# Attention of the third layer: three rounded products for the scores of six batches, with the folded keys split beforehand

## The chip, the cores and the metric

The kernel runs on one core of a Trainium2 chip, on the engines TensorE (PE), VectorE (DVE), ScalarE (ACT), GpSimd (POOL) and on the DMA queues that SyncE (SP) issues. The metric is the time of one execution on the device in microseconds (us); lower is better. Of a kernel three runs are shown with their median, and one more execution is taken with the hardware profiler.

## The reference

Four layers follow one another on `x` (8 batches, 256 rows, 256 wide) with a context of 64 rows for each batch. The last one, which the change touches, is two rounds of attention and a feed-forward part (MLP), each on a normalised `x` with a residual:

```python
h = _layer_norm(x, ln1_scale, ln1_offset)
x = res + _cross_attention(h, xf_1, ...)      # 16 heads of 128, 64 keys and one bias key
h = _layer_norm(x, ln2_scale, ln2_offset)
x = res + _cross_attention(h, xf_2, ...)
h = _layer_norm(x, ln_mlp_scale, ln_mlp_offset)
h = gelu(h @ w_fc1 + b_fc1) @ w_fc2 + b_fc2
```

In an attention `logits = qh @ kh.T / sqrt(128)` for each head, then a softmax over 65 keys, then the weighted values and an output projection.

## The kernel before

Rows of `x` stand in `xr` as 16 tiles of 128 rows (two for each batch). Ahead of each of the two attentions a stage works head by head and folds the query weights into the keys and the output weights into the values: `g3` holds for every batch the folded keys of all 16 heads (two halves of the width by 128 partitions, 1024 columns for 16 heads of 64 keys), `v3` the folded values. So a tile's scores are the normalised tile times `g3` of its batch: 1024 columns, in two PSUM banks.

`attend(a)` is the attention itself, for `a` of 0 and 1. It runs over batches `i` and the two tiles `k` of a batch; a step named (i, k + 2) is a tile further on. I number tiles by n = 2i + k, 0 to 15. Each engine has its own fixed order, and semaphores (`wait`) join them:

- PE, in `batch`: `scores` of tile n + 2; `turn` of tile n (eight transposes of its weights); `turn_normed` of tile n + 3 (two transposes of the normalised rows, into bank 6 of PSUM); `rows_out` of tile n (sixteen passes over `v3`).
- DVE: `stats` of n + 4; `shifted` of n + 2, which is a maximum over each head (L2040), a small operation here called the floor (L2042, 16 columns) and the shift out of PSUM into `p3` (L2043); `normed` of n + 4 (L2032); `inverse` of n + 2, a sum (L2050) and a reciprocal (L2051); `residual` of n (L2056).
- ACT: `copied` of n (the transposed weights); `normed` of n + 3 (bank 6 into `hT`); `weights` of n + 2 (the exponential, in place in `p3`).
- POOL: `bias` of n (row of `xr` plus a vector into the buffer `xb3`, L2359); `root3` of n + 4 (one column, L2131); `weights` of n + 2 (`p3` times the reciprocal into `pn3`, L2353).

A tile's `turn` comes two steps of PE after its `scores`. Matrix products of plain floats run on PE as two instructions each, so a tile's four products of scores (two column halves by two halves of the width) are eight in the trace.

In the second attention, from batch 4 on, `feed` puts first steps of the MLP into the same loops: on DVE `mlp_stats` and `mlp_normed`, on POOL `mlp_root`, then from a tile later `mlp_up_low` (L2283, the low part of a quarter of the first MLP weights, `wa_low`), on PE `mlp_turn` (two transposes into bank 6), on ACT `mlp_columns` (bank 6 into `xc3`) ahead of the exponential, and copies of weights behind it.

The MLP already works with rounded floats (type fp32r, here "rounded"): an operand is split into a high part, rounded, and a low part, the rest, and a product is the sum of three, high by high, high by low and low by high (`PARTS`).

Buffers overlap on purpose: `hT` and `xb3` lie in `cT`, which has been split by then.

Of the kernel before, what the change touches and what calls it, by code (L numbers as in the profile page):

```python
# [69 lines left out]
BUNS = 3  # L70

KEYS3 = H3 * SC


CONST = dict(ident=(0, P), quarter=(128, 4), parity=(132, 2), half=(134, 2), minus_half=(136, 1))
# [72 lines left out]
def build(nc, io, out):  # L148
    ctx = ExitStack()
    with ctx:  # L150
# [7 lines left out]


        xr = sb("xr", [P, NQ, D])  # L160
        cT = sb("cT", [P, KT, C])
        cst = sb("cst", [P, NCONST])
        vec = sb("vec", [P, NVEC])
# [117 lines left out]


        late = ExitStack()
        g3 = sb("g3", [P, KT, B, KEYS3], where=late)
        v3 = sb("v3", [P, B, HP, D], where=late)
        hn = [sb(f"hn{t}", [P, D], where=late) for t in range(2)]
        st3 = sb("st3", [P, 6], where=late)
# [1 line left out]
        mx3 = [sb(f"mx3_{t}", [P, H3], where=late) for t in range(2)]  # L289
        sm3 = [sb(f"sm3_{t}", [P, H3], where=late) for t in range(2)]  # L290
        hT = [cT[:, t, 0:KT * P].rearrange("p (k n) -> p k n", k=KT) for t in range(2)]
        xb3 = [cT[:, t, KT * P:KT * P + D] for t in range(2)]
        pT3 = [sb("pT3_0", [P, 4, P], where=late)]
        sb("beside_l2", [P, 72], where=late)
        bun_m3 = sb("bun_m3", [P, KT * F + FT * D], where=late)
# [106 lines left out]


        E3 = tallies("attn_pe", own_pe, normed=2, scores=2, turned_a=2, turned_b=2, out=2)
        D3t = tallies("attn_dve", own_dve, stats=2, mean=2, eps=2, normed=2, max=2, floor=2, shifted=2, sum=2, inverse=2, rows=2)
        A3 = tallies("attn_act", own_act, normed=2, weights=2, copied_a=2, copied_b=2)
        G3 = tallies("attn_pool", own_pool, root=2, bias=2, weights=2)

        def attn_end(t, a):
            return t.end((a + 1) * B)  # L410
# [226 lines left out]
        def _(pe):  # L637
# [514 lines left out]
            def attend(a):  # L1152


                def wait(t, i, k):
                    pe.wait_ge(t.sem, t.at(i, k + a * B * t.per))

                def turn_normed(i, k, first=False):
                    wait(D3t["normed"], i, k)
                    wait(A3["normed"], i, k - 1)  # L1160
                    if first:
                        for t in (DH["out"], AH["out"]):
                            pe.wait_ge(t.sem, t.end((a + 1) * H3))
                    else:
                        for move, tile in feed(a, i, k - 4) if k >= 4 else feed(a, i - 1, k - 2):
                            if move == "T":
                                pe.wait_ge(AM[1]["xc"].sem, AM[1]["xc"].at(0, tile))
                    for kt in range(KT):
                        last = tr(ps[:, 6, kt * P:(kt + 1) * P], hn[k % 2][:, kt * P:(kt + 1) * P], ident)
                    last.then_inc(E3["normed"].sem, 1)  # L1170

                def scores(i, k):
                    t, b = k % 2, i + k // 2
                    wait(A3["normed"], i, k)
                    wait(D3t["shifted"], i, k - 2)
                    for c in range(2):
                        for kt in range(KT):
                            last = mm(ps[:, 2 * t + c, :], hT[t][:, kt, :], g3[:, kt, bass.ds(b, 1), c * 512:(c + 1) * 512],  # L1178
                                      start=kt == 0, stop=kt == KT - 1)
                    last.then_inc(E3["scores"].sem, 1)  # L1180

                def turn(i, k):
                    t = k % 2
                    wait(G3["weights"], i, k)
                    p = pn3[t][:, :, :].rearrange("p h k -> p (h k)")
                    for half, name in ((0, "a"), (1, "b")):
                        wait(A3[f"copied_{name}"], i, k - 1)
                        for n in range(4):
                            blk = 4 * half + n
                            last = tr(ps[:, 4 + half, n * P:(n + 1) * P], p[:, blk * P:(blk + 1) * P], ident)  # L1190
                        last.then_inc(E3[f"turned_{name}"].sem, 1)

                def rows_out(i, k, half):
                    o = ps[:, 7, 0:D]
                    wait(A3["copied_" + "ab"[half]], i, k)
                    if half == 0:
                        wait(D3t["rows"], i, k - 1)
                    for n in range(4):
                        last = mm(o, pT3[half][:, n, :], v3[:, bass.ds(i, 1), 4 * half + n, :], start=half == 0 and n == 0,  # L1199
                                  stop=half == 1 and n == 3)  # L1200
                    if half:
                        last.then_inc(E3["out"].sem, 1)

                def batch(i, left=NQ):
                    for k in range(2):
                        if k + 2 < left:
                            scores(i, k + 2)
                        turn(i, k)
                        if k + 3 < left:
                            turn_normed(i, k + 3)  # L1210
                        rows_out(i, k, 0)
                        rows_out(i, k, 1)
                        for move, tile in feed(a, i, k):
                            if move == "T":
                                if k + 3 < left:
                                    wait(A3["normed"], i, k + 3)
                                mlp_turn(0, tile, bank=6)

                pe.wait_ge(D2["rows"].sem, D2["rows"].end(NQ))
                scores(0, 0)  # L1220
                turn_normed(0, 2, first=True)
                pe.wait_ge(DH["small"].sem, DH["small"].end(a + 1))
                scores(0, 1)
                for i in range(B - 2):
                    batch(i)
                batch(B - 2, left=4)
                batch(B - 1, left=2)
# [12 lines left out]
        def _(act):  # L1240
# [342 lines left out]
            def attend(a):  # L1583
# [3 lines left out]
                def normed(i, k):  # L1587
                    wait(E3["normed"], i, k)
                    wait(E3["scores"], i, k - 2)
                    copy(hT[k % 2][:, :, :], ps[:, 6, 0:D].rearrange("p (k n) -> p k n", k=KT)).then_inc(A3["normed"].sem, 1)  # L1590

                def weights(i, k):
                    wait(D3t["shifted"], i, k)
                    exp(p3[k % 2][:, :, :], p3[k % 2][:, :, :], scale=SCALE3).then_inc(A3["weights"].sem, 1)

                def copied(i, k):
                    wait(E3["out"], i, k - 1)
# [5 lines left out]
                def batch(i, left=NQ, first=False):  # L1603
                    for k in range(2):
# [7 lines left out]
                                mlp_columns(0, t, bank=6)  # L1612
                        if k + 2 < left:
                            weights(i, k + 2)
                        if a == 0 and i == B - 2:
                            rounded(H3, k)
                        for move, n in feed(a, i, k):
# [9 lines left out]

                normed(0, 2)
                weights(0, 0)
                batch(0, first=True)  # L1630
                for i in range(1, B - 2):
                    batch(i)
# [13 lines left out]
        def _(dve):  # L1646
# [362 lines left out]
            def attend(a):  # L2009
# [36 lines left out]
                def inverse(i, k):  # L2046
# [3 lines left out]
                    own3("sum", i, k, v.tensor_reduce(sm3[t][:, :], p3[t][:, :, :], X, ALU.add))  # L2050
                    v.reciprocal(sm3[t][:, :], sm3[t][:, :]).then_inc(D3t["inverse"].sem, 1)  # L2051

                def residual(i, k):
                    wait(E3["out"], i, k)
                    wait(G3["bias"], i, k)
                    v.tensor_tensor(rows(i, k), ps[:, 7, 0:D], xb3[k % 2], ALU.add).then_inc(D3t["rows"].sem, 1)  # L2056

                def batch(i, left=NQ):
                    for k in range(2):
                        if k + 4 < left:  # L2060
                            stats(i, k + 4)
                        if k + 2 < left:
                            shifted(i, k + 2)
                        for move, t in feed(a, i, k):
                            if move == "T":
                                mlp_normed(0, t)
                        if k + 4 < left:
                            normed(i, k + 4)
                        if k + 2 < left:
                            inverse(i, k + 2)  # L2070
                        residual(i, k)
                        if a == 0 and (i, k) == (B - 3, 1):
                            dve.wait_ge(dma_ln, 32)
                            head_columns(H3)
                        for move, t in feed(a, i, k):
                            if move == "N":
                                mlp_stats(0, t)
# [39 lines left out]
        def _(pool):  # L2117
# [223 lines left out]
            def attend(a):  # L2341
# [12 lines left out]
                                    ).then_inc(G3["weights"].sem, 1)  # L2354

                def bias(i, k):
                    wait(D3t["rows"], i, k - 2)
                    settle(pool)
                    g.tensor_tensor(xb3[k % 2], xq(i, k), vs3[:, :], ALU.add).then_inc(G3["bias"].sem, 1)  # L2359

                def batch(i, left=NQ):
                    for k in range(2):
# [2 lines left out]
                            root3(i, k + 4)  # L2365
                        if k + 2 < left:
                            weights(i, k + 2)
                        if a == 0 and (i, k) in ((B - 2, 1), (B - 1, 0)):
                            low(H3, 1 - k)
                        for move, t in feed(a, i, k):  # L2370
# [26 lines left out]
                for k in range(2):  # L2397
                    root3(0, k + 2)
                    weights(0, k)
                for i in range(B - 2):  # L2400
                    batch(i)
                batch(B - 2, left=4)
# [85 lines left out]
```

## Time and profile before

| | us |
|---|---|
| median of three runs (1110.98 to 1113.6) | 1111.76 |
| profiled execution, its own time | 1112.76 |
| its span, first to last instruction | 1110.9 |
| PE busy in the span | 1042.6 (94%) |
| DVE, ACT, POOL busy | 727.4, 603.7, 446.8 |

The attentions lie from 644 to 780 us and from 874 to 1015 us; ahead of each stands its stage of heads, behind the second the MLP. Shares of busy time are means over all stages. What a stage is limited by is read from its own stretch: from the order of the instructions on each engine and from what ended the idle time ahead of them, which the timeline gives in brackets as the idle time and the engine that released the instruction.

### The profile page before, as it was taken

The page shows a single profiled execution, that of the slowest core. Times are in us where ns is not written, and L with a number is a line of the kernel's source. Part 1 is how long each engine was busy: PE and PEld are TensorE (multiplying, and loading weights), DVE is VectorE, ACT ScalarE, POOL GpSimd, SP SyncE. Part 2 cuts the span into 40 slices and gives each one's busy share as a digit, 9 for nine tenths or more (in the row PEclk, how much of TensorE's full clock was granted, in tenths as well). Part 3 has the DMA queues.
Part 4 walks back from the last instruction along what each step waited for, and adds up shares of the span by engine and source line. Part 5 has one row for each costly group of instructions (what it writes and reads, how often), then busy time and mean ns, then how long its engine had stood idle before and what let it go on. Part 6 is the DMA issues. An engine that isn't in the chain of part 4 may idle for free.

```text
span 1110.9 us, 18504 instructions
## 1 busy us (share of the span) xinstructions
PE 1042.6 (94%) x6532; PEld 763.4 (69%) x6532; DVE 727.4 (65%) x1494; ACT 603.7 (54%) x1114; POOL 446.8 (40%) x430
## 2 busy tenths in 40 slices
PE   6889889799999879999999999999999999999998
PEld 4767766456665546777678856667788666667887
DVE  5868884566767552356488877665789676673553
ACT  3667774466665664556378733223687532345543
POOL 3778784633331031112034524333345244356341
PEclk9989999999999999999999999999999999999999
DMA  8010002643332101100022200000232100000000
GB/s 303 7 31 2 2 16 81 185 123 94 94 94 67 51 27 38 66 2 20 16 73 94 88 28 1 1 1 1 77 96 77 76 1 1 1 1 1 20 29 29
DMA packets 37153, 55.95 MB, mean 50 GB/s; under 512 B 12551, under 2 KB 29511, under 8 KB 34759
## 3 DMA queue, kind: packets, MB, share of 16 engines
q1 hardware_dynamic: 34998, 54.25, 15.5%
q8 instruction: 53, 0.87, 0.3%
q10 hardware_dynamic: 2064, 0.52, 0.2%
q14 instruction: 38, 0.30, 0.1%
HBM read 45.34 MB, written 9.18 MB: 49 GB/s over the span
## 4 chain that ended last, share of the span: by engine, by line
PE 72%; POOL 8%; DVE 7%; issue 5%; ACT 4%; SPq 1%; DMA 1%; ACTq 0%; POOLq 0%; DVEq 0%
PE ps L1199 9%; PE ps L911 8%; PE ps L1085 8%; PE ps L1178 7%; PE ps L981 5%; PE ps L1096 4%; PE ps L1106 4%; PE ps L862 4%; PE ps L760 4%; POOL p L2165 3%; PE ps L829 3%; PE ps L982 3%; PE ps L843 2%; ACT pT L1242 2%; PE ps L881 1%
## 5 line engine op out<-in xcount | busy, mean ns | idle before, releaser
L1242 ACT ACTIVATE pT<-ps 128x512 f32<-128x512 f32 (+1 forms) x144 | 74.1, 558 | 152.9 <-PE ps L1190 119.2
L1781 DVE TENSOR_REDUCE nm<-ps 128x1 f32<-128x320 f32 x256 | 114.3, 486 | 54.3 <-PE ps L829 52.1
L1199 PE MATMUL ps<-v,pT 128*128 128x256 f32 x512 | 120.4, 389 | 7.0 <-DVE xr L2056 3.8
L2353 POOL TENSOR_TENSOR pn<-p,sm 128x1024 f32<-128x1024 f32 x32 | 60.9, 1902 | 151.6 <-DVE sm L2051 151.6
L2295 POOL TENSOR_TENSOR wl<-bun_m,wh 128x512 fp32r<-128x512 f32 x64 | 80.5, 1261 | 100.4 <-ACT wh L1242 100.4
L1178 PE MATMUL ps<-g,cT 128*128 128x512 f32 x256 | 114.8, 592 | 0.0
L1199 PEld LDWEIGHTS ps<-v,pT 128*128 128x128 f32 x512 | 95.8, 192 | 26.1 <-ACT pT L1242 11.9
L981 PE MATMUL ps<-wb,hid_high 128*128 128x512 f32 x256 | 97.0, 416 | 0.0
L1245 ACT ACTIVATE pT<-ps 128x512 f32<-128x512 f32 x160 | 85.3, 607 | 16.3 <-PE ps L843 16.1
L1245 ACT ACTIVATE p<-p 128x1024 f32<-128x1024 f32 (+1 forms) x64 | 68.4, 1070 | 41.5 <-DVE p L2043 39.9
L1178 PEld LDWEIGHTS ps<-g,cT 128*128 128x128 f32 x256 | 48.2, 190 | 48.1 <-issue 46.9
L829 PE MATMUL ps<-ks,qs 97*128 97x320 bf16 x256 | 69.4, 305 | 9.9 <-DVE nm L1781 6.5
L1866 DVE TENSOR_TENSOR hid_low<-hidf,hid_high 128x512 fp32r<-128x512 f32 x64 | 47.5, 743 | 43.4 <-ACT hid_high L1242 43.2
L982 PE MATMUL ps<-wb,hid_low 128*128 128x256 f32 x256 | 71.7, 280 | 0.0
L1451 ACT ACTIVATE hidf<-ps,vec 128x512 f32<-128x512 f32 x64 | 44.1, 689 | 44.5 <-PE ps L911 44.2
L2165 POOL TENSOR_TENSOR p<-p,mx 128x1024 f32<-128x1024 f32 x32 | 60.9, 1903 | 14.1 <-DVE mx L1716 14.1
L2311 POOL TENSOR_TENSOR xbm<-xr,row 128x256 f32<-128x256 f32 x32 | 23.4, 735 | 99.4 <-DVE xr L1893 92.3
L2050 DVE TENSOR_REDUCE sm<-p 128x16 f32<-128x1040 f32 x32 | 39.6, 1236 | 35.2 <-ACT p L1245 35.2
L2040 DVE TENSOR_REDUCE mx<-ps 128x16 f32<-128x1024 f32 x32 | 39.1, 1221 | 31.9 <-PE ps L1178 31.9
L981 PEld LDWEIGHTS ps<-wb,hid_high 128*128 128x128 f32 x256 | 48.1, 188 | 14.4 <-issue 4.8
L2131 POOL TENSOR_TENSOR mv<-mv,cst 128x1 f32<-128x1 f32 x48 | 27.3, 569 | 61.9 <-DVE mv L1726 33.0
L829 PEld LDWEIGHTS ps<-ks,qs 97*128 97x128 bf16 x256 | 22.6, 97 | 42.2 <-DVE nm L1781 22.0
(235 smaller groups left out, 2630.7 us busy)
## 6 DMA issues: line engine op xcount, KB each, us to landing
bun_m<-in_heads SPq DMA_DIRECT2D x32, 515.0 KB, 3.5
ks<-k_parts SPq DMA_DIRECT2D x48, 160.0 KB
qs<-q_parts SPq DMA_DIRECT2D x48, 128.0 KB
q_parts<-qp SPq DMA_DIRECT2D x8, 384.0 KB, 3.3
k_parts<-kp SPq DMA_DIRECT2D x8, 384.0 KB, 3.2
w<-in_w SPq DMA_DIRECT2D x2, 1024.0 KB, 4.8
xr<-in_x SPq DMA_DIRECT2D x1, 2048.0 KB, 16.0
out<-xr SPq DMA_DIRECT2D x16, 128.0 KB, 1.7
```

The lines of the kernel that those rows point to most:

```text
L829: mm(ps[:, u % 2, 0:KEYS1], qs1[i % 3][0:MASK_ROW + 1, h, t * P:(t + 1) * P], ks1[i % 3][0:MASK_ROW + 1, h, :], start=True, stop=True).the ...
L911: last = mm(ps[:, f % 2, :], w["wa"][a][:, kt, f * P:(f + 1) * P], w["x"][i % 2][b][:, kt, :], start=n == 0 and kt == 0, stop=n == len(PAR ...
L981: mm(ps[:, 2 + t, :], high, w["wb"][:, f, :, :].rearrange("p c d -> p (c d)"), start=f == 0, stop=False)
L982: last = mm(ps[:, 2 + t, 0:D], low, w["wb"][:, f, 0, :], start=False, stop=f == FT - 1)
L1085: last = mm(ps[:, bank, :], head_weights(m, a)["w" + name[0]][:, kt, :], cp3[b][:, kt, :], start=n == 0 and kt == 0, stop=n == len(PARTS) ...
L1178: last = mm(ps[:, 2 * t + c, :], hT[t][:, kt, :], g3[:, kt, bass.ds(b, 1), c * 512:(c + 1) * 512], start=kt == 0, stop=kt == KT - 1)
L1199: last = mm(o, pT3[half][:, n, :], v3[:, bass.ds(i, 1), 4 * half + n, :], start=half == 0 and n == 0, stop=half == 1 and n == 3)
L1242: return nc.scalar.activation(o, x, ACT.Identity, bias=bias, scale=scale)
L1245: return nc.scalar.activation(o, x, ACT.Exp, bias=bias, scale=scale)
L1781: v.tensor_reduce(nm1[i % 2][:, t, h:h + 1], ps[:, u % 2, 0:KEYS1], X, ALU.max, negate=True).then_inc(D1t["maxima"].sem, 1)
L2165: g.tensor_tensor(p, p, mx0[u][:, :].unsqueeze(2).broadcast_to([P, H0 // 2, SC]), ALU.subtract).then_inc(G0s["shifted"].sem, 1)
L2295: g.tensor_tensor(wl3[m % 2][:, cols], bun[m % BUNS][:, cols], wh3[m % 2][:, cols].bitcast(F32), ALU.subtract).then_inc(GH["low"].sem, 1)
```

## The change

Scores of tiles of batches 2 to 7 become three products of rounded floats, twelve instructions with 512 columns in place of eight. Both operands have to be split:

- The folded keys of a batch b, 1024 columns for each half `kt` of the width. `g_high` on ACT rounds them into the place of batch b - 2, whose scores are over (`gs3` lies over `g3`); `g_low` on POOL subtracts that from the keys in place. One half is split in a step of a tile: in step (i, k) half 1 - k of batch i + k + 2, so batches 2 to 7 take twelve steps of `g_high` and `g_low` in each attention, one ahead of the loop and eleven in it, to (5, 0). On ACT `g_high` stands behind the exponential, on POOL `g_low` behind `weights` and ahead of what `feed` gives.
- The normalised rows. ACT's `normed` writes the high part into `hs3` (over `cT`), and DVE's new `normed_low` subtracts it from bank 6 of PSUM. It stands between `normed` of n + 4 and `inverse` of n + 2. PE waits for it ahead of `scores`, ahead of the next `turn_normed`, and ahead of `mlp_turn`.
- The low part of `hs3` takes the place of `xb3`, so the bias is added to `xr` in place, after the row's normalisation.

```diff
+PARTS3 = 2
...
+        hs3 = sb("hs3", [P, 2, 2, KT, P], F32R, where=over_c)
...
+        gs3 = sb("gs3", [P, KT, B, KEYS3], F32R, where=late)
...
+        def in_parts(t, a, b, k):
+            return t.at(a * (B - PARTS3) + b - PARTS3, k)
...
 def turn_normed(i, k, first=False):
                     wait(A3["normed"], i, k - 1)
+                    if i + (k - 1) // 2 >= PARTS3:
+                        pe.wait_ge(D3t["normed_low"].sem, in_parts(D3t["normed_low"], a, i + (k - 1) // 2, (k - 1) % 2))
...
 def scores(i, k):
                     wait(D3t["shifted"], i, k - 2)
-                    for c in range(2):
+                    if b >= PARTS3:
+                        pe.wait_ge(D3t["normed_low"].sem, in_parts(D3t["normed_low"], a, b, t))
+                        pe.wait_ge(G3["g_low"].sem, in_parts(G3["g_low"], a, b, KT - 1))
+                        for c in range(2):
+                            for n, (p, q) in enumerate(PARTS):
+                                for kt in range(KT):
+                                    last = mm(ps[:, 2 * t + c, :], hs3[:, t, p, kt, :], gs3[:, kt, b if q else b - PARTS3, c * 512:(c + 1) * 512],
+                                              start=n == 0 and kt == 0, stop=n == len(PARTS) - 1 and kt == KT - 1)
+                    for c in range(0 if b >= PARTS3 else 2):
...
                                     wait(A3["normed"], i, k + 3)
+                                    pe.wait_ge(D3t["normed_low"].sem, in_parts(D3t["normed_low"], a, i + (k + 3) // 2, (k + 3) % 2))
                                 mlp_turn(0, tile, bank=6)
...
+                    o = hs3[:, k % 2, 0, :, :] if i + k // 2 >= PARTS3 else hT[k % 2][:, :, :]
+                    copy(o, ps[:, 6, 0:D].rearrange("p (k n) -> p k n", k=KT)).then_inc(A3["normed"].sem, 1)
...
+                def g_high(b, kt):
+                    wait(E3["scores"], b - PARTS3, 1)
+                    copy(gs3[:, kt, b - PARTS3, :], g3[:, kt, b, :]).then_inc(A3["g_high"].sem, 1)
...
                             weights(i, k + 2)
+                        if i + k + PARTS3 < B:
+                            g_high(i + k + PARTS3, 1 - k)
...
+                g_high(PARTS3, 0)
                 batch(0, first=True)
...
+                def normed_low(i, k):
+                    t = k % 2
+                    wait(A3["normed"], i, k)
+                    v.tensor_tensor(hs3[:, t, 1, :, :], ps[:, 6, 0:D].rearrange("p (k n) -> p k n", k=KT),
+                                    hs3[:, t, 0, :, :].bitcast(F32), ALU.subtract).then_inc(D3t["normed_low"].sem, 1)
...
-                    v.tensor_tensor(rows(i, k), ps[:, 7, 0:D], xb3[k % 2], ALU.add).then_inc(D3t["rows"].sem, 1)
+                    v.tensor_tensor(rows(i, k), ps[:, 7, 0:D], rows(i, k), ALU.add).then_inc(D3t["rows"].sem, 1)
...
                             normed(i, k + 4)
+                        if k + 3 < left and i + (k + 3) // 2 >= PARTS3:
+                            normed_low(i, k + 3)
...
 def bias(i, k):
-                    wait(D3t["rows"], i, k - 2)
+                    wait(D3t["normed"], i, k)
                     settle(pool)
-                    g.tensor_tensor(xb3[k % 2], xq(i, k), vs3[:, :], ALU.add).then_inc(G3["bias"].sem, 1)
+                    g.tensor_tensor(xq(i, k), xq(i, k), vs3[:, :], ALU.add).then_inc(G3["bias"].sem, 1)
+
+                def g_low(b, kt):
+                    pool.wait_ge(A3["g_high"].sem, in_parts(A3["g_high"], a, b, kt))
+                    g.tensor_tensor(gs3[:, kt, b, :], g3[:, kt, b, :], gs3[:, kt, b - PARTS3, :].bitcast(F32), ALU.subtract
+                                    ).then_inc(G3["g_low"].sem, 1)
...
                             weights(i, k + 2)
+                        if i + k + PARTS3 < B:
+                            g_low(i + k + PARTS3, 1 - k)
...
                     weights(0, k)
+                g_low(PARTS3, 0)
```

## Rows read from the trace of the kernel before

**Rows 1.** The page's first line: span of the profiled execution.

```profile
span 1110.9 us, 18504 instructions
```

**Rows 2.** Busy time by stretch: length, PE, PEld, DVE, ACT, POOL, clock, DMA, GB/s.

```profile
680.00:750.00 70.00, 69.18 (x289) 47.01 (x288) 44.73 (x84) 20.51 (x35) 26.97 (x27) 1.00 0.00 1
```

**Rows 3.** Timeline, PE, scores of tile 10: start us, us, engine, line, operation, out<-in, count.

```profile
719.81 3.60 PE L1178 MATMUL ps<-g,cT 128*128 128x512 f32 x8
723.24 1.04 PE L1190 MATMUL ps<-cst,pn 128*128 128x128 f32 x8
```

**Rows 4.** Timeline, DVE, tile 10 from its maximum; in brackets idle time and releaser.

```profile
723.44 1.22 DVE L2040 TENSOR_REDUCE mx<-ps 128x16 f32<-128x1024 f32 x1 [1.89 <-PE ps L1178]
724.70 0.18 DVE L2042 TENSOR_SCALAR p<-mx 128x16 f32<-128x16 f32 x1
724.92 1.22 DVE L2043 TENSOR_TENSOR p<-ps,p 128x1024 f32<-128x1024 f32 x1
726.06 0.40 DVE L2032 TENSOR_SCALAR hn<-xr,mv 128x255 f32<-128x255 f32 x1
727.28 1.24 DVE L2050 TENSOR_REDUCE sm<-p 128x16 f32<-128x1040 f32 x1 [0.82 <-ACT p L1245]
```

**Rows 5.** Timeline, POOL: weights of tile 10, then bias and root.

```profile
728.88 1.90 POOL L2353 TENSOR_TENSOR pn<-p,sm 128x1024 f32<-128x1024 f32 x1 [5.24 <-DVE sm L2051]
730.74 0.72 POOL L2359 TENSOR_TENSOR cT<-xr,vs 128x256 f32<-128x256 f32 x1
731.42 0.55 POOL L2131 TENSOR_TENSOR mv<-mv,cst 128x1 f32<-128x1 f32 x1
```

**Rows 6.** Timeline, second attention with the MLP's steps: its transpose, then the sum.

```profile
975.49 0.41 PE L896 MATMUL ps<-cst,hnm 128*128 128x128 f32 x2 [0.46 <-issue]
977.74 1.24 DVE L2050 TENSOR_REDUCE sm<-p 128x16 f32<-128x1040 f32 x1 [2.02 <-ACT p L1245]
```

**Rows 7.** Timeline, PE, MLP: first of 48 rounded products, and what follows the last.

```profile
1085.04 0.62 PE L911 MATMUL ps<-xp_high,wa_high 128*128 128x512 f32 x2
1095.95 0.39 PE L981 MATMUL ps<-wb,hid_high 128*128 128x512 f32 x1
```

**Rows 8.** Groups by line and shape: count, busy us, mean ns, idle before: copy, residual.

```profile
L1242 ACT ACTIVATE cp_high<-cT 128x1024 fp32r<-128x1024 f32 x1 | 1.1, 1061 | 0.0
L2056 DVE TENSOR_TENSOR xr<-ps,cT 128x256 f32<-128x256 f32 x32 | 11.8, 369 | 20.2 <-PE ps L1199 14.2 <-POOL cT L2359 6.0
```

**Rows 9.** POOL's operations of this width: one line's ns min/median/max, one group.

```profile
L2278 POOL TENSOR_TENSOR xp_low<-xc,xp_high x4: 2352/2396/2412, 1004.9 to 1077.9; 128x1024 fp32r<-128x1024 f32 x4
L2174 POOL CAST pc<-tc 128x1024 bf16<-128x1024 f32 x1 | 1.0, 1037 | 0.0
```

**Rows 10.** Timeline, second attention: a floor on DVE, and POOL beside it.

```profile
972.50 1.27 POOL L2283 TENSOR_TENSOR wa_low<-bun_m,wa_high 128x512 fp32r<-128x512 f32 x1
973.11 0.70 DVE L2042 TENSOR_SCALAR p<-mx 128x16 f32<-128x16 f32 x1
973.73 0.72 POOL L2359 TENSOR_TENSOR cT<-xr,vs 128x256 f32<-128x256 f32 x1
```

**Rows 11.** Timeline, POOL's weights of single tiles, a first floor, scores of tile 14.

```profile
659.88 1.90 POOL L2353 TENSOR_TENSOR pn<-p,sm 128x1024 f32<-128x1024 f32 x1 [3.96 <-DVE sm L2051]
661.73 0.18 DVE L2042 TENSOR_SCALAR p<-mx 128x16 f32<-128x16 f32 x1
753.16 3.17 PE L1178 MATMUL ps<-g,cT 128*128 128x512 f32 x7
753.89 1.90 POOL L2353 TENSOR_TENSOR pn<-p,sm 128x1024 f32<-128x1024 f32 x1 [5.25 <-DVE sm L2051]
889.71 1.90 POOL L2353 TENSOR_TENSOR pn<-p,sm 128x1024 f32<-128x1024 f32 x1 [3.96 <-DVE sm L2051]
958.71 1.90 POOL L2353 TENSOR_TENSOR pn<-p,sm 128x1024 f32<-128x1024 f32 x1 [5.25 <-DVE sm L2051]
988.55 1.90 POOL L2353 TENSOR_TENSOR pn<-p,sm 128x1024 f32<-128x1024 f32 x1 [4.37 <-DVE sm L2051]
```

More of the change, by code:

```diff
@@ L160, in build @@
         xr = sb("xr", [P, NQ, D])
+        over_c = ExitStack()
+        hs3 = sb("hs3", [P, 2, 2, KT, P], F32R, where=over_c)
+        over_c.close()
         cT = sb("cT", [P, KT, C])
@@ L283, in build @@
         late = ExitStack()
-        g3 = sb("g3", [P, KT, B, KEYS3], where=late)
+        over_g = ExitStack()
+        g3 = sb("g3", [P, KT, B, KEYS3], where=over_g)
+        over_g.close()
+        gs3 = sb("gs3", [P, KT, B, KEYS3], F32R, where=late)
         v3 = sb("v3", [P, B, HP, D], where=late)
@@ L291, in build @@
         hT = [cT[:, t, 0:KT * P].rearrange("p (k n) -> p k n", k=KT) for t in range(2)]
-        xb3 = [cT[:, t, KT * P:KT * P + D] for t in range(2)]
         pT3 = [sb("pT3_0", [P, 4, P], where=late)]
@@ L404, in build @@
         E3 = tallies("attn_pe", own_pe, normed=2, scores=2, turned_a=2, turned_b=2, out=2)
-        D3t = tallies("attn_dve", own_dve, stats=2, mean=2, eps=2, normed=2, max=2, floor=2, shifted=2, sum=2, inverse=2, rows=2)
-        A3 = tallies("attn_act", own_act, normed=2, weights=2, copied_a=2, copied_b=2)
-        G3 = tallies("attn_pool", own_pool, root=2, bias=2, weights=2)
+        D3t = tallies("attn_dve", own_dve, normed_low=2, stats=2, mean=2, eps=2, normed=2, max=2, floor=2, shifted=2, sum=2, inverse=2, rows=2)
+        A3 = tallies("attn_act", own_act, g_high=KT, normed=2, weights=2, copied_a=2, copied_b=2)
+        G3 = tallies("attn_pool", own_pool, g_low=KT, root=2, bias=2, weights=2)
+        def in_parts(t, a, b, k):
+            return t.at(a * (B - PARTS3) + b - PARTS3, k)
         def attn_end(t, a):
@@ L1175, in scores @@
                     wait(D3t["shifted"], i, k - 2)
-                    for c in range(2):
+                    if b >= PARTS3:
[7 more added lines that the diff above has]
+                    for c in range(0 if b >= PARTS3 else 2):
                         for kt in range(KT):
-                            last = mm(ps[:, 2 * t + c, :], hT[t][:, kt, :], g3[:, kt, bass.ds(b, 1), c * 512:(c + 1) * 512],
+                            last = mm(ps[:, 2 * t + c, :], hT[t][:, kt, :], g3[:, kt, b, c * 512:(c + 1) * 512],
                                       start=kt == 0, stop=kt == KT - 1)
@@ L1589, in normed @@
                     wait(E3["scores"], i, k - 2)
-                    copy(hT[k % 2][:, :, :], ps[:, 6, 0:D].rearrange("p (k n) -> p k n", k=KT)).then_inc(A3["normed"].sem, 1)
+                    o = hs3[:, k % 2, 0, :, :] if i + k // 2 >= PARTS3 else hT[k % 2][:, :, :]
+                    copy(o, ps[:, 6, 0:D].rearrange("p (k n) -> p k n", k=KT)).then_inc(A3["normed"].sem, 1)
                 def weights(i, k):
```

## The prediction

> **What bounds the kernel now.** The profile's cores and page come first: the span is 1110.9 us [rows 1], the profiled execution took 1112.76 us, so 1.86 us lie around the span, and the median of the three timed runs is 1111.76 us, 1.00 us below the profiled one. Then the busy time by stretch [rows 2]: between 680 and 750 us, well inside the first attention, PE works 69.18 of 70 us at the full granted clock, DVE 44.73, ACT 20.51, POOL 26.97. So a tile there costs what PE needs. Call T(n) the start of POOL's `weights` of tile n. From T(10) to T(13) of the first attention, 728.88 to 753.89 [rows 5, 11], three tiles take 25.01 us: **8.34 us a tile**. Last the timelines of one tile. The reader is to see the order on DVE: maximum, floor, shifted, normalisation, a wait for ACT's exponential, sum, reciprocal; before the maximum DVE stood idle 1.89 us for PE [rows 4]. POOL then does `weights`, bias, root, and had waited 5.24 us before that [rows 5]. A product of `weights` is used by PE more than a tile later, so the long chain through DVE and POOL costs nothing today; only its throughput could.
>
> **PE's part.** One tile's scores run from 719.81 to 723.24 [rows 3], eight passes in 3.43 us. A product of two rounded parts with 512 columns is there in the MLP: 48 between 1085.04 and 1095.95 [rows 7], 0.227 us each with its weight load beside it. Twelve of them make 2.73 us, so a tile saves **0.70 us** on PE. Tiles of batches 2 to 7 are 12 in an attention, 24 in all: 16.8 us if PE still set the pace, at 7.64 us a tile. Whether it does is decided by the other three engines.
>
> **ACT's part.** 12 copies of 128x1024 for each attention (`g_high`): 1.06 us by the copy of the same shape [rows 8]. ACT is busy 20.51 of 70 us [rows 2], and the copy is queued behind the exponential, when ACT has nothing to do until the next transposes. The queue behind it holds `copied` of the next tile. I cost it at nothing; without that cover it would be 1.06 us a tile. The copies of `hT` change their address alone.
>
> **DVE's part.** `normed_low`, 256 columns, one operand in PSUM: 0.37 us by the residual [rows 8]. It stands between normalisation and sum. The normalisation ends at 726.46 and the sum waits until 727.28 for the exponential [rows 4], 0.82 us, so 0.37 fits. If the normalisation is late, it shows: then sum, reciprocal and residual are queued behind it. PE's new waits for it hold up everything on PE; in an undisturbed tile it would be done before PE has finished the tile ahead.
>
> **POOL's part.** 12 subtractions of 128x1024 into rounded floats for each attention (`g_low`). The same shape and types took 2352 to 2412 ns, four times in the last phase [rows 9]. From below the only bound of this width is a one-operand cast, 1.04 us [rows 9], and `weights` itself at 1.90 [rows 5]. I take 2.35, since two operands of equal shape and the type are the same. By the Trainium skill, GPSIMD Engine Reference, section 3.1, a two-operand operation costs about 2.6 cycles an element; that makes an estimate of 2.2 us, and the sum below would be 3.6 us less. The trace's 2.35 decides. The bias into `xr` in place keeps its 0.72 us and its place in the queue, and its new wait (for the row's normalisation) was over long before. No DMA is moved or added, and SP's queue is untouched.
>
> **Where the subtraction bites.** It is issued right behind `weights`, ahead of the next bias and root. First, the root behind it is late, and DVE's normalisation waits for that. Second, and worse, the **floor**. A floor takes 0.18 us [rows 4], but 0.70 when POOL was in the middle of an operation: it began at 973.11 while POOL ran `wa_low` from 972.50 to 973.77, and ended at 973.81, 0.04 behind POOL's end, although another POOL operation had been issued at 973.73 [rows 10]. So a floor that meets a running POOL operation ends with it. The Trainium skill, SBUF — State Buffer, section Who interferes with whom, has the rule for this: a VectorE tensor_scalar in its two-port mode and a GpSimd operation exclude one another for the whole instruction. The trace agrees in that floor, and the rule speaks against this change; without it the sum would be the first rival's.
>
> Where will the floor meet the subtraction? The subtraction runs from T + 1.86 (730.74 less 728.88, rows 5) to T + 4.21. Paced by PE, a tile's floor comes 4.18 us before the next T (724.70 and 728.88 [rows 4, 5]). With a period of 7.64 that is T + 3.46, in the middle. It stays held, and the loop from one `weights` to the next is: 1.86 to the subtraction's start, 2.35 for it, 0.04 to the floor's end, 0.04 to shifted (724.88 to 724.92), 2.36 from there to the sum (727.28), 1.60 to `weights` (728.88) [rows 4, 5]: **8.25 us**. At that period the floor would come unheld at T + 4.07, still before T + 4.21: the state keeps itself. So nearly the whole 0.70 us is given back.
>
> **First attention.** The twelve subtractions stand behind T(1) to T(12). T(1) is 659.88 [rows 11]; T(13) becomes 659.88 + 12 x 8.25 = 758.88 against 753.89, 4.99 late, because DVE used to run ahead in the first tiles and now can't. From there PE is pressed again. In the new order `normed_low` ends, and scores of tile 14 start, about 2.0 us before T(13) (shifted start + 1.14 + 0.40 + 0.37 + 0.04, and T is 3.96 after the shifted start [rows 4, 5, 8]): 756.9 against 753.16 [rows 11], 3.7 late. Two tiles of cheaper scores give back 1.4. **+2.3 us.**
>
> **Second attention.** T(1) 889.71, T(10) 958.71 [rows 11]. Nine periods bring T(10) to 963.96. Then the MLP's first steps are fed in. Before, PE waited there already: the MLP's transpose (975.49) came 0.46 us after PE was free [rows 6]. Its new wait for `normed_low` closes a longer loop: `weights` 1.86, subtraction 2.31 to the next start, MLP root 0.52 and `wa_low` 1.23 (the durations 0.55 and 1.27 less some 0.03 by which the next starts ahead of an end), bias 0.68, root 0.55, 0.04, normalisation 0.31 to 0.40, `normed_low` 0.37, 0.04, from the MLP's transpose to the sum 2.25, 1.60 to `weights` [rows 4 to 6, 8 to 10]: 11.75 us. Two tiles have that (T(11) to T(13)); T(10) to T(11) has no `wa_low`, 10.53. T(13) becomes 963.96 + 10.53 + 2 x 11.75 = 997.99 against 988.55 [rows 11]: 9.44 late. I leave what follows as it was, since it has no subtraction and is held by the same ring of transpose, exponential and sum. **+9.4 us.**
>
> **Sum:** +11.7 us. Against the profiled execution 1112.76 gives 1124.5; 1.00 below it, like the median before, is **1123.5 us**. A microsecond on the subtraction is 24 on the sum: at 2.41 it is 1.4 more.
>
> **Rivals.** (1) The floor isn't held, or gets in ahead of the subtraction; then the loop runs through the root: 1.86 + 2.31 + 0.68 + 0.55 + 0.04 + 0.31 to 0.40 + 0.37 + 1.60, 7.7 to 7.8 us. First attention 12 x 0.5 less, second 9 x 0.5 less: sum +1.2, **1113 us**, no change. For it: the floor at 661.73, 0.05 us before `weights` of 659.88 ended, kept its 0.18 [rows 11]. Against it: that was T + 1.85, with DVE never waiting and without the residual (0.36 [rows 8]) that later tiles have ahead of it; theirs come at T + 2.1 or later, when the subtraction runs. 12%. (2) **Faster:** the subtraction is short. From 1.77 us down the sum is below -2.2 us (11.7 + 2.2 over 24 is 0.58); at 1.74 PE takes over; at the cast's 1.04 the first attention saves 12 x 0.70, the second 7 x 0.70 up to T(10), and the fed tiles lose 0.3 (9.22 + 2 x 10.44 against 29.84): 13.0 less, **1099 us**. Against it: every two-operand row of this width is 1.90 or more. 12%. (3) The products don't run in one pass: at the 0.43 us of today's pass twelve take 5.1 us, 24 x 1.7 us more, **1153 us**. Rows 7 speak against it. 2%. (4) The floor misses the gap and waits through the bias too, 0.72 us in up to 21 tiles: **1138 us**; the floor of rows 10 didn't. 5%.
>
> **How the numbers follow.** My forecast has 69%: 1116 to 1128 with the subtraction between 2.1 and 2.45 us and some error in the tails. The range goes down to rival 1 and the upper edge of rival 2, so 1109 to 1128. About 0.2% is what a measurement of this kernel can tell from no change: below 1109.5 is 12% of rival 2 and 2% of unnamed causes, 14%; within it rival 1, 12%; slower 74%.
>
> **What would show it.** In the profile after: scores of 2.7 us where PE isn't waiting; T to T of 8.2 to 8.3 us from tile 1 to 13 in both attentions; floors near 2 us long ending with the subtraction; PE idle for `normed_low` ahead of scores; fed tiles near 11.7 us. Floors of 0.18 us, or a subtraction well under 2 us, would prove me wrong, and a period of 7.64 us would say that PE still sets the pace.

## The result, and the profile after

The median of the changed kernel is **1123.67 us** (four runs, 1119.99 to 1128.9) against 1111.37 (four runs, 1108.02 to 1113.6): a ratio of 1.0119, 95% interval 1.0089 to 1.015. It is slower by 1.2%, and 0.2 us from the number on record. That it came so near is partly luck, since the four runs lie 9 us apart. The profiled execution took 1123.19 us.

The page's first line, and then the busy time of the stretch of [rows 2] (length, PE, PEld, DVE, ACT, POOL, granted clock, DMA share, GB/s), of after:

```profile
span 1121.3 us, 18802 instructions
```

```profile
680.00:750.00 70.00, 66.11 (x321) 53.04 (x320) 62.11 (x95) 29.09 (x42) 44.37 (x35) 1.00 0.00 1
```

In [rows 2] PE was busy for 69.18 of these 70 us; now it has gaps, at the full clock, and DVE went from 44.73 to 62.11. Of these 17.4 us more, 3.8 are `normed_low` and 12.6 are floors, which do no more than before: a held instruction counts as busy. The groups of instructions between 690 and 740 us show it, six floors of 16 columns with 10.6 us; the next two rows are the whole run's floors and subtractions (minimum, median and maximum in ns).

```profile
L2071 DVE TENSOR_SCALAR p<-mx 128x16 f32<-128x16 f32 x6 | 10.6, 1769 | 0.2
```

```profile
L2071 DVE TENSOR_SCALAR p<-mx x32: 181/1750/2075, 649.0 to 1010.3; 128x16 f32<-128x16 f32 x32
...
L2400 POOL TENSOR_TENSOR gs<-g,gs x24: 2340/2350/2378, 661.4 to 990.1; 128x1024 fp32r<-128x1024 f32 x24
```

One tile in the timeline of after, POOL, DVE and PE in turn (start, duration, engine, line, operation; in brackets the idle time ahead and its releaser). It answers to [rows 3 to 5]:

```profile
708.20 1.90 POOL L2390 TENSOR_TENSOR pn<-p,sm 128x1024 f32<-128x1024 f32 x1 [2.85 <-DVE sm L2080]
710.06 2.35 POOL L2400 TENSOR_TENSOR gs<-g,gs 128x1024 fp32r<-128x1024 f32 x1
...
716.45 1.90 POOL L2390 TENSOR_TENSOR pn<-p,sm 128x1024 f32<-128x1024 f32 x1 [2.85 <-DVE sm L2080]
...
709.39 1.22 DVE L2069 TENSOR_REDUCE mx<-ps 128x16 f32<-128x1024 f32 x1 [0.19 <-PE ps L1194]
710.65 1.80 DVE L2071 TENSOR_SCALAR p<-mx 128x16 f32<-128x16 f32 x1
712.48 1.23 DVE L2072 TENSOR_TENSOR p<-ps,p 128x1024 f32<-128x1024 f32 x1
713.64 0.41 DVE L2061 TENSOR_SCALAR hn<-xr,mv 128x255 f32<-128x255 f32 x1
713.97 0.42 DVE L2085 TENSOR_TENSOR hs<-ps,hs 128x256 fp32r<-128x256 f32 x1
714.85 1.24 DVE L2079 TENSOR_REDUCE sm<-p 128x16 f32<-128x1040 f32 x1 [0.46 <-ACT p L1266]
...
714.64 3.01 PE L1194 MATMUL ps<-gs,hs 128*128 128x512 f32 x12 [0.38 <-DVE hs L2085]
```

The subtraction runs from 710.06 to 712.41. The floor starts at 710.65 and ends at 712.45, 0.04 behind it. Everything after it is a chain without room: shifted, exponential, sum, `weights` at 716.45, 8.25 us after the one before. PE, which set the pace, now waits 0.38 us for `normed_low` ahead of the scores. Note that no bracket names the lock: the floor has no idle time ahead of it, it is only long.

### The profile page after: what moved, and what is told of

It reads as the page before. It is cut to its first block, busy times and chain, and to the rows that moved or that the text cites. A ratio compares the mean times of both kernels' runs of the same rounds, so it can differ in the third digit from the quotient of the medians.

```text
span 1121.3 us, 18802 instructions
## 1 busy us (share of the span) xinstructions
PE 1034.4 (92%) x6628; PEld 781.0 (70%) x6628; DVE 768.8 (69%) x1518; ACT 626.9 (56%) x1138; POOL 503.0 (45%) x454
## 4 chain that ended last, share of the span: by engine, by line
PE 55%; POOL 15%; issue 14%; DVE 8%; ACT 3%; SPq 2%; DMA 2%; POOLq 0%; ACTq 0%; DVEq 0%
PE ps L921 8%; PE ps L1095 8%; PE ps L991 5%; PE ps L1106 4%; PE ps L1116 4%; PE ps L872 4%; POOL pn L2390 3%; POOL p L2202 3%; PE ps L839 3%; PE ps L770 3%; PE ps L992 3%; PE ps L853 2%; POOL mv L2168 2%; POOL xr L2396 2%; POOL gs L2400 1%
## 5 line engine op out<-in xcount | busy, mean ns | idle before, releaser
L1194 PE MATMUL ps<-gs,hs 128*128 128x512 f32 x288 | 74.1, 407 | 9.8 <-DVE hs L2085 9.8
L1194 PEld LDWEIGHTS ps<-gs,hs 128*128 128x128 f32 x288 | 53.9, 194 | 28.0 <-issue 17.4
L2400 POOL TENSOR_TENSOR gs<-g,gs 128x1024 fp32r<-128x1024 f32 x24 | 56.5, 2352 | 0.0
```

Of the source, the lines that this page charges most:

```text
L1194: last = mm(ps[:, 2 * t + c, :], hs3[:, t, p, kt, :], gs3[:, kt, b if q else b - PARTS3, c * 512:(c + 1) * 512], start=n == 0 and kt == 0, ...
```

## The experiments

All are edits of the changed kernel. The kernel before ran beside each set: median 1110.40 us for the first four kernels below, 1111.91 for the others. "Plain" is the usual T to T away from the ends of the first attention, "fed" T(11) to T(12) and T(12) to T(13) of the second, "attentions" the two stretches from T(0) to T(15) together, less the same 236.80 us of before. All three are from the timelines.

| kernel | plain us | fed us | attentions us | median us | ratio to before, 95% |
|---|---|---|---|---|---|
| before | 8.34 | 9.21, 9.21 | 0 | | 1 |
| after | 8.25 | 12.17, 11.93 | +12.5 | 1123.67 | 1.0119 (1.0089 to 1.015) |
| e1_floor | 7.70 | 12.17, 11.92 | +3.3 | 1113.78 | 1.0036 (1.0009 to 1.0063) |
| e2_tiny | 7.65 | 10.05, 10.05 | -9.2 | 1103.94 | 0.9941 (0.9912 to 0.997) |
| e3_late | 7.42 and 9.45 | 11.89, 11.90 | +10.1 | 1120.71 | 1.0076 (1.0052 to 1.0101) |
| e7_low_first | 8.25 | 10.38, 10.38 | +8.7 | 1122.15 | 1.0097 (1.0053 to 1.0141) |
| e4_floor_late | 7.68 | 11.56, 11.59 | +1.2 | 1109.99 | 0.9977 (0.9951 to 1.0003) |
| e9_floor_first | 7.67 | 10.40, 10.38 | -5.1 | 1105.84 | 0.994 (0.9907 to 0.9973) |
| e8_all | 7.67 | 9.04, 9.03 | -7.2 | 1107.21 | 0.9952 (0.9928 to 0.9975) |
| e5_half | 7.2 and 7.86 | 10.83, 10.85 | -5.9 | 1105.59 (one run) | |

The theory: the floor is held by the subtraction. Its rival: POOL's added time alone makes the loop long, by way of the root, and the floor is long without harm.

**e1_floor** leaves the subtraction alone and computes the floor in another form: a maximum over two columns, one of them zero, negated. The buffer of two columns and the setting of its zeros, once ahead of the loops, are not shown.

```diff
-own3("max", i, k, v.tensor_reduce(mx3[t][:, :], sc, X, ALU.max, negate=True))
+own3("max", i, k, v.tensor_reduce(mx3[t][:, :, 0], sc, X, ALU.max))
...
-own3("floor", i, k, v.tensor_scalar(p3[t][:, :, SC], mx3[t][:, :], 0.0, None, ALU.min))
+own3("floor", i, k, v.tensor_reduce(p3[t][:, :, SC], mx3[t][:, :, :], X, ALU.max, negate=True))
```

> The changed kernel with the floor computed by another operation: the maximum goes into a two-column buffer whose second column is zero, and the floor is a reduction over the two columns (one SBUF input, 32 elements, some 0.2 us) instead of a tensor_scalar. POOL's order and every wait stay. Theory (the floor is held by POOL's subtraction): floors of about 0.2 us, the time from one POOL weights to the next falls from 8.25 to about 7.65 us (the loop through the late root), fed tiles stay near 11.8; about 10 us less than the changed kernel, so within 2 us of the kernel before. Rival 1 (the late root alone sets the loop) and rival 2 (PE's wait for normed_low alone sets it): periods stay at 8.25 and the time stays that of the changed kernel.

All 32 floors of e1_floor are short, though POOL works as before (minimum, median, maximum in ns):

```profile
L2072 DVE TENSOR_REDUCE p<-mx x32: 187/189/191, 647.0 to 999.9; 128x16 f32<-128x32 f32 x32
```

Plain tiles fall to 7.70 us, the attentions by 9.1 of the 12.5 us. So the held floor is most of the loss, shown by taking it away. (I had looked for a median within 2 us of the kernel before; it is 3.4 above.) What is left has the prediction's second place: the timeline of e1_floor has the normalisation waiting for the root, and the sum directly behind `normed_low`, so the chain goes through POOL's queue:

```profile
717.76 0.41 DVE L2062 TENSOR_SCALAR hn<-xr,mv 128x255 f32<-128x255 f32 x1 [0.77 <-POOL mv L2173]
718.09 0.42 DVE L2086 TENSOR_TENSOR hs<-ps,hs 128x256 fp32r<-128x256 f32 x1
718.43 1.22 DVE L2080 TENSOR_REDUCE sm<-p 128x16 f32<-128x1040 f32 x1
```

**e2_tiny** keeps everything but the subtraction's width; the second product reads high parts where there is no low one.

```diff
-g.tensor_tensor(gs3[:, kt, b, :], g3[:, kt, b, :], gs3[:, kt, b - PARTS3, :].bitcast(F32), ALU.subtract
+g.tensor_tensor(gs3[:, kt, b, 0:16], g3[:, kt, b, 0:16], gs3[:, kt, b - PARTS3, 0:16].bitcast(F32), ALU.subtract
```

> The changed kernel with POOL's subtraction cut to 16 of 1024 columns; the low parts of the folded keys are left out (the second product reads the high part again), so the scores are less exact. PE, DVE and ACT do as much as in the changed kernel. Theory: POOL no longer meets the floor, PE sets the pace again at about 7.6 us a tile, fed tiles near 10.1; some 21 us less than the changed kernel, 11 less than the kernel before. Rival 2 (PE's wait for normed_low): 8.25 us a tile stay, no gain beyond 2 us. Rival 3 (the rounded products don't pay on PE): PE busy without gaps and periods of 8.3.

The subtraction takes 0.22 us, the floor 0.18 (median 0.183, at most 0.887), plain tiles 7.65, and DVE's timeline has its wait for PE ahead of the maximum again:

```profile
713.20 1.23 DVE L2069 TENSOR_REDUCE mx<-ps 128x16 f32<-128x1024 f32 x1 [1.21 <-PE ps L1194]
714.46 0.18 DVE L2071 TENSOR_SCALAR p<-mx 128x16 f32<-128x16 f32 x1
```

So PE's saving is real and PE sets the pace once POOL is out of the way. But the kernel is only 0.6% under before, 6.5 us where I had looked for 11; the part on the rivals below says why.

**e3_late** moves the subtraction within POOL's queue, behind bias and root and ahead of the next `weights`, where POOL idles for some 3 us.

```diff
+if i + PARTS3 < B:
+    g_low(i + PARTS3, k)
 if k + 2 < left:
     weights(i, k + 2)
-if i + k + PARTS3 < B:
-    g_low(i + k + PARTS3, 1 - k)
```

> The changed kernel with POOL's subtraction moved from behind weights to ahead of the next weights, behind bias and root, one piece a tile, the first one in the loop's first tile. The floor stays a tensor_scalar. Theory: the root is early again, but the floor now and then meets the moved subtraction: tiles of 7.3 us as long as DVE is ahead, and once PE has caught up a tile of about 9.4 us among them, fed tiles near 11.4; about 10 us less than the changed kernel. Rival 1 (late root): 7.6 us in every tile and no long floors. Rival 2 (PE's wait for normed_low): 8.25 stay.

It gave some 2 us (2.4 in the attentions), where I had looked for about 10. I had the long tiles now and then; nearly every second tile is one, 9.45 us beside 7.42, and the timeline shows the subtraction and the floor at the start of a long one:

```profile
687.30 2.35 POOL L2400 TENSOR_TENSOR gs<-g,gs 128x1024 fp32r<-128x1024 f32 x1
...
687.49 2.19 DVE L2071 TENSOR_SCALAR p<-mx 128x16 f32<-128x16 f32 x1
```

The idle time of POOL is when DVE makes its floor. In the tile ahead the floor (679.85, 0.18 us) came 0.02 us before the subtraction (679.87) and was free. So the size that I expected fell, and the lock stands: the floor is held where it starts inside the subtraction, and a 0.2 us shift decides.

**e7_low_first** swaps two steps of DVE, so that `normed_low`, for which PE waits, no longer queues behind a normalisation that waits for POOL's root. The floor stays.

```diff
-if k + 4 < left:
-    normed(i, k + 4)
 if k + 3 < left and i + (k + 3) // 2 >= PARTS3:
     normed_low(i, k + 3)
+if k + 4 < left:
+    normed(i, k + 4)
```

> The changed kernel with normed_low ahead of the normalisation on DVE instead of behind it. Theory: plain tiles keep 8.25 us, since the floor is held as before; the fed tiles lose the ring through the late root, from 11.9 to about 10.2 us, so 3.5 to 5 us less than the changed kernel, all of it in the second attention. Rival 2 (PE's wait for normed_low sets the plain tiles): scores start 0.4 us earlier in each tile and periods fall to about 7.8, in both attentions, 10 us less.

Plain tiles stay at 8.25, fed ones fall from 12.17 and 11.93 to 10.38. In the timeline of e7_low_first `normed_low` is over before POOL's root lets the normalisation go:

```profile
979.93 0.41 DVE L2085 TENSOR_TENSOR hs<-ps,hs 128x256 fp32r<-128x256 f32 x1
981.13 0.41 DVE L2061 TENSOR_SCALAR hn<-xr,mv 128x255 f32<-128x255 f32 x1 [0.79 <-POOL mv L2168]
```

The two costs sit in different tiles here: the floor in the plain ones, the queue behind the root in the fed ones. That plain tiles stay also speaks against PE's wait for `normed_low` as what sets them. The attentions fall by 3.8 us in the profile; the ratio, 1.0097 against 1.0119, is too wide to show it.

**e9_floor_first** joins the edits of e1_floor and e7_low_first, whose diffs stand above; the heart of them:

```diff
-own3("floor", i, k, v.tensor_scalar(p3[t][:, :, SC], mx3[t][:, :], 0.0, None, ALU.min))
+own3("floor", i, k, v.tensor_reduce(p3[t][:, :, SC], mx3[t][:, :, :], X, ALU.max, negate=True))
...
+normed_low(i, k + 3)
 normed(i, k + 4)
-normed_low(i, k + 3)
```

> Both single changes together: the floor as a reduction over two columns, and normed_low ahead of the normalisation; POOL's order as in the changed kernel. Theory: the loop through the late root is 0.4 us shorter than with the reduction alone (7.70), so about 7.3 us while DVE runs ahead and PE's own 7.6 to 7.7 after that; fed tiles 10.3, 9.4, 9.4. Some 20 us less than the changed kernel, 8 to 11 less than the kernel before. If the floor and the ring of the fed tiles were not separate causes, the gains of the two (10 and 4 us) would not add up.

It is 0.6% faster than the kernel before. The two gains do not add up, as I had them: 9.1 and 3.8 us apart in the attentions, 17.6 together. With the floor free, the swap also shortens the loop through the root: plain tiles of the first attention are 7.38 us until PE sets 7.67, against 7.70 in e1_floor, where one more tile took 8.81 at the lower clock. In its timeline the floor runs unheld inside the subtraction, and PE goes from `rows_out` to scores to the next turn with no idle time, so its pace is PE's:

```profile
705.21 2.37 POOL L2405 TENSOR_TENSOR gs<-g,gs 128x1024 fp32r<-128x1024 f32 x1
...
706.83 0.19 DVE L2072 TENSOR_REDUCE p<-mx 128x16 f32<-128x32 f32 x1
...
710.09 3.12 PE L1195 MATMUL ps<-gs,hs 128*128 128x512 f32 x12
713.05 1.03 PE L1211 MATMUL ps<-cst,pn 128*128 128x128 f32 x8
```

The fed tiles took 10.4 us where I had 9.4. Their timeline shows another instruction that is held: the MLP's normalisation (L1857) is released by its root just when POOL goes on to `wa_low`, and takes 1.34 us, against 0.40 undisturbed. `normed_low`, for which PE waits, is queued behind it:

```profile
977.06 1.26 POOL L2325 TENSOR_TENSOR wa_low<-bun_m,wa_high 128x512 fp32r<-128x512 f32 x1
...
977.13 1.34 DVE L1857 TENSOR_SCALAR hnm<-xr,mvm 128x256 f32<-128x256 f32 x1 [0.33 <-POOL mvm L2173]
978.39 0.41 DVE L2086 TENSOR_TENSOR hs<-ps,hs 128x256 fp32r<-128x256 f32 x1
```

**e4_floor_late** joins e1_floor and e3_late:

```diff
-own3("floor", i, k, v.tensor_scalar(p3[t][:, :, SC], mx3[t][:, :], 0.0, None, ALU.min))
+own3("floor", i, k, v.tensor_reduce(p3[t][:, :, SC], mx3[t][:, :, :], X, ALU.max, negate=True))
...
+g_low(i + PARTS3, k)
 weights(i, k + 2)
-g_low(i + k + PARTS3, 1 - k)
```

> The floor as a reduction and POOL's subtraction ahead of the next weights, behind bias and root. Theory: without a floor that can be held, the tiles of 9.45 us of the moved subtraction are gone; 7.2 to 7.4 us while DVE runs ahead, then PE's 7.65; fed tiles 10.6, 9.5, 9.5; 7 us less than the kernel before. Rival (the moved subtraction costs by its place in POOL's queue, not through the floor): tiles of 9.4 us remain.

Plain tiles are PE's, 7.68 us, so the rival's tiles of 9.4 us did not come. The fed tiles missed: 11.56 us where I had 9.5. The timeline of one of them:

```profile
968.32 2.34 POOL L2405 TENSOR_TENSOR gs<-g,gs 128x1024 fp32r<-128x1024 f32 x1
...
968.38 2.42 DVE L2062 TENSOR_SCALAR hn<-xr,mv 128x255 f32<-128x255 f32 x1
970.72 0.41 DVE L2086 TENSOR_TENSOR hs<-ps,hs 128x256 fp32r<-128x256 f32 x1
...
971.23 0.41 PE L907 MATMUL ps<-cst,hnm 128*128 128x128 f32 x2 [3.48 <-DVE hs L2086]
```

The root releases the normalisation, and the subtraction starts behind the root too. Now the normalisation is held, 2.42 us in place of 0.41, and PE waits behind `normed_low`. The median is 1.9 us under before, where I had 7, and its interval includes no change.

**e8_all** puts `normed_low` first in that kernel (e1_floor, e3_late and e7_low_first together):

```diff
+normed_low(i, k + 3)
 normed(i, k + 4)
-normed_low(i, k + 3)
```

> All three: floor as a reduction, normed_low ahead of the normalisation, POOL's subtraction ahead of the next weights. Theory: first tiles near 7.0 us, then PE's 7.65, fed tiles 10.6, 9.0, 9.0; 8 us less than the kernel before, within 3 us of the version that leaves POOL's order alone, since PE sets the pace in both.

The fed tiles fall to 9.04 us, below the 9.21 of before, which bears that reading out: the normalisation is still held (2.35 and 2.31 us), but PE no longer waits behind it. The next cover is gone, though. The subtraction is now so late that PE's timeline has scores waiting for it once, and T(13) to T(14) is 9.84 us against 8.76 in e9_floor_first:

```profile
984.50 1.86 PE L1195 MATMUL ps<-gs,hs 128*128 128x512 f32 x7 [1.70 <-POOL gs L2405]
```

The median is 4.7 us under before, where I had 8. Of e8_all and e9_floor_first neither is shown to be the faster.

**e5_half** is e2_tiny with 512 columns, run once.

```diff
-g.tensor_tensor(gs3[:, kt, b, :], g3[:, kt, b, :], gs3[:, kt, b - PARTS3, :].bitcast(F32), ALU.subtract
+g.tensor_tensor(gs3[:, kt, b, 0:512], g3[:, kt, b, 0:512], gs3[:, kt, b - PARTS3, 0:512].bitcast(F32), ALU.subtract
```

> The changed kernel with POOL's subtraction over half of the columns (512 of 1024, about 1.27 us each); the low parts of the other half of the keys are left out. Theory: the sum falls by 24 us for each microsecond of a subtraction until PE sets the pace: held floors are shorter by 1.08, so the loop would be 7.15 us, below PE's 7.65, and PE is reached after some tiles; fed tiles near 10.7; about 18 us less than the changed kernel, of which 2 to 3 us are left to the one with 16 columns.

The subtraction takes 1.275 us (median). Plain tiles repeat 7.2, 7.86, 7.86, in the mean 7.65, PE's pace; floors in the longer ones are 0.39 to 0.61 us. Half the subtraction is short enough for PE to be the bound again. That fits the 1.74 us at which the prediction lets PE take over, a length that no run has.

## Why the prediction was right

**The loop.** 8.25 us by six terms; 8.25 measured, in both attentions (eleven tiles of the first, eight from T(2) on in the second at 8.23 to 8.26). Subtraction 2.35, floor ends 0.04 behind it, sum 2.37 behind shifted, `weights` 1.60 behind the sum: each term stands in the tile above. That it is the floor is shown by e1_floor, where its rival, the way through the root, set 7.70 us, as worked out (7.7 to 7.8) for the case of an unheld floor. Rival 1's sum of +1.2 us was too low by 2.2: against the 1110.40 beside it e1_floor's 1113.78 is +3.4. Of that, 1.1 us is the one tile of 8.81, whose scores ran at the lower clock, and 0.8 us the fed tiles, 10.72, 12.17 and 11.92.

**One tile was not held.** I had the loop from T(1) on. T(1) to T(2) is 7.39 in the first attention and 7.40 in the second. The timeline of after has the first floor just ahead of the subtraction:

```profile
661.40 0.18 DVE L2071 TENSOR_SCALAR p<-mx 128x16 f32<-128x16 f32 x1
...
661.42 2.38 POOL L2400 TENSOR_TENSOR gs<-g,gs 128x1024 fp32r<-128x1024 f32 x1
```

So T(13) of the first attention was 4.13 us late relative to T(1), not 4.99, and T(10) of the second 4.38, not 5.25. I had seen this floor free before [rows 11] and argued from the later tiles; it was the step from "state keeps itself" to "from the first tile on" that failed.

**First attention.** Scores of tile 14 start at 755.89 against 753.16, 2.7 late where I had 3.7. By the heads' first product, 782.64 against 780.32, 2.3 us are left, the number on record. Two errors cancel: the free tile (0.9) and less given back behind T(13) than the 1.4 I took.

**Fed tiles.** 10.66, 12.17 and 11.93 against 10.53, 11.75 and 11.75. The chain is the one described; here is the 12.17 in the timeline of after, POOL, DVE and PE, and then the window behind it (PEclk is the figure after POOL's):

```profile
976.06 1.90 POOL L2390 TENSOR_TENSOR pn<-p,sm 128x1024 f32<-128x1024 f32 x1 [4.73 <-DVE sm L2080]
977.92 2.35 POOL L2400 TENSOR_TENSOR gs<-g,gs 128x1024 fp32r<-128x1024 f32 x1
...
982.70 0.54 POOL L2168 TENSOR_TENSOR mv<-mv,cst 128x1 f32<-128x1 f32 x1
983.28 0.41 DVE L2061 TENSOR_SCALAR hn<-xr,mv 128x255 f32<-128x255 f32 x1 [1.12 <-POOL mv L2168]
983.61 0.42 DVE L2085 TENSOR_TENSOR hs<-ps,hs 128x256 fp32r<-128x256 f32 x1
984.13 0.66 PE L906 MATMUL ps<-cst,hnm 128*128 128x128 f32 x2 [3.64 <-DVE hs L2085]
984.44 5.34 PE L1194 MATMUL ps<-gs,hs 128*128 128x512 f32 x12
```

```profile
984.00:990.00 6.00, 5.87 (x18) 4.74 (x19) 3.09 (x11) 3.23 (x5) 1.77 (x1) 0.54 0.00 0
```

From `normed_low`'s start to the MLP's transpose it is 0.52 where I had 0.41 (the operation is 0.42, not 0.37; the residual of [rows 8] was near, not equal), and the bias took 0.05 more. In this tile the MLP's transpose also ran at the lower clock, 0.66 in place of 0.41 us, which makes up the 0.24 by which 12.17 exceeds 11.93. The scores at 5.34 us are off the chain. From T(0), itself 2.31 later, to T(15) the second attention is 9.5 longer; +9.4 was forecast. Here, too, errors cancel: the free tile took 0.9 off, the fed tiles put 0.7 on and the tile behind them 0.2. So the mechanism is borne out, and the nearness of the two sums is in part luck.

**The tail.** I left it as it was. It was 1.7 shorter in the profile, by the last `rows_out`: before, then after.

```profile
1009.84 5.38 PE L1199 MATMUL ps<-v,pT 128*128 128x256 f32 x16 [1.89 <-DVE xr L2056]
```

```profile
1021.66 3.69 PE L1219 MATMUL ps<-v,pT 128*128 128x256 f32 x16 [1.89 <-DVE xr L2091]
```

Both have the same idle time ahead. The window around it has a granted clock of 0.76 in before (1009 to 1016 us) and of 1.00 in after (1021 to 1026). No step of the change touches this, and the other traces have both times behind the same idle time (1.88 to 1.89 us): 5.38 in e2_tiny, e3_late, e7_low_first and e9_floor_first, 3.69 in the other four. I count it as scatter. The spans then differ by 2.3 + 9.5 - 1.7 + 0.3 (from the end of this `rows_out` to the end of the span, 95.94 against 95.68) = 10.4, the sum on record was 11.7, and the medians differ by 12.3.

**The rivals.** The second had the right direction and was too large. At 1.04 us of subtraction I gave 1099, 13.0 less; e2_tiny with 0.22 us has 9.2 less in the attentions, 6.5 less in the median. The mis-sized term is "12 x 0.70": tiles 1 to 4 of an attention weren't paced by PE before (6.03 to 6.63 us), so cheaper scores save nothing there, and two of them are 0.2 longer in e2_tiny (6.80). The fed tiles lost 1.0, not 0.3. In the third, a product in more than one pass, scores would have been over 5 us; they are 3.01 in the tile above at the full clock, the last one's end included. The 0.70 us of a tile came out in two parts: where PE sets the pace, in e2_tiny, twelve products take 2.94 us up to the turn behind them, not 2.73, and from the start of `rows_out` to the next scores it is 3.37 us, not the 3.56 of before, which no term of the sum had. In the fourth, a floor would have waited through the bias as well, 1.75 + 0.72 us; the longest is 2.075.

## What to carry to other kernels

Taking time from the engine that sets the pace pays only as far as the next loop allows: before moving work to an idle engine, add up the longest ring through it, with its place in each queue, and look at what the other engines run at that moment, as idle time of POOL is no room where VectorE then has an instruction that POOL holds. A tiny instruction in the middle of a chain is worth another form, if one exists that isn't held; here another form of it turned +1.2% into +0.4%, and putting the step for which TensorE waits ahead of one that waits for GpSimd brought it to -0.6%. A move that frees one instruction needs a look at which instruction lands in the new place.

## What the runs showed of the hardware beyond that

- The lock depends on the instruction's form. Held by a running POOL operation: the floor of 16 columns as a tensor_scalar (2.41 us at most, in e3_late), the normalisation of 255 columns (to 2.43, in e4_floor_late) and the MLP's of 256 (to 2.43, in e3_late). Not held: the same floor as a reduction (0.191 at most in 32), and a tensor_scalar of one column (0.15 us at 711.87 in e9_floor_first, while POOL's `weights` ran from 711.02 to 712.93). The Trainium skill, SBUF — State Buffer, section Who interferes with whom, has it that a tensor_scalar can enter a two-port mode in which it and a GpSimd operation exclude one another, and that on this chip a tensor_reduce never contends. The trace agrees in the held forms and in the free reductions, 32 of 32. That the one-column form goes free is taken from these rows.
- The granted clock can fall to the lower of its two levels (1.2 of 2.4 GHz) behind a wait of PE inside an attention. Scores took 5.34 us after 3.64 us of idle time (above), 4.58 after 2.40 in e1_floor and 4.58 after 2.06 in e7_low_first (the windows of both from 671 to 676 us have 0.66); behind 2.24 us in e7_low_first they took 3.01. So the length of the wait alone does not tell whether the clock falls. A change that makes PE wait can so cost twice, though in the fed tile only 0.24 us of it lay on the chain.
